# A transformer block with adaptive modulation on one core: attention's tail, the modulation and the first normalisations reordered

### What is the reference?

```python
mod = (_silu(L0_c) @ L0_wmod).reshape(L0_c.shape[0], 6, 1, -1)
sa, ca, ga, sb, cb, gb = (mod[:, i] for i in range(6))
ga = (2 * (ga >= 0) - 1) * jnp.maximum(jnp.abs(ga), 0.25)
gb = (2 * (gb >= 0) - 1) * jnp.maximum(jnp.abs(gb), 0.25)
h = _layernorm(x) * (1 + ca) + sa
# attention: q, k, v = h @ W + b; rope(q), rope(k); softmax over all keys,
# then the lower triangle of the weights; out = (weights @ v) @ Wo + bo
x = x + ga * attention(h)
h = _layernorm(x) * (1 + cb) + sb
# feed-forward: u = fwht(h * SU_ug); silu(u @ Wgate.T) * (u @ Wup.T);
# fwht(... * SU_dp) @ Wdown.T, with column scales
x = x + gb * ffn(h)
```

### Which lines change?

In attention's start, the split of the value weights goes ahead of the first evictions (ScalarE) and between the two rotations (VectorE), and the addition that ends the first keys' rotation goes from GpSimd to VectorE; the key projection of group 1 changes places with value tile 1, with the waits that go with it. In the first step of every group but the first, the transposes of one head go ahead of the projection. In the tail, output tiles 6 and 7 go into score banks, tile 6 goes behind the last transposes of the weights, the high parts of sequence 2's attention output go from VectorE to ScalarE's end, and their low parts to GpSimd's end. In `stage_project` the eight products of the modulation become two, put first on VectorE, and `evacuate(0)` goes ahead of `normalize(1)`.

```diff
             if m == 0:
-                return ((("v", 0, 0, 12), ("v", 1, 0, 12)), (("k", 1, 0, 12), ("v", 2, 0, 12)),
+                return ((("v", 0, 0, 12), ("k", 1, 0, 12)), (("v", 1, 0, 12), ("v", 2, 0, 12)),
                         (("v", 3, 0, 12),), (("q", 2, 0, 12),))[q]
...
         POOL_OT = {(13, 0): ((0, 0), (0, 1)), (13, 2): ((0, 2), (0, 3)), (14, 2): ((3, 0),), (15, 0): ((1, 0), (1, 1)),
-                   (15, 1): ((1, 2), (1, 3)), (15, 2): ((3, 1),), (15, 3): ((2, 0), (2, 1))}
+                   (15, 1): ((1, 2), (1, 3)), (15, 2): ((3, 1),)}
         POOL_X = {(13, 1): (0,), (13, 3): (1,), (14, 0): (2,), (14, 1): (3,), (14, 3): (4,), (15, 2): (5, 6), (15, 3): (7,)}
...
                 ht_hi, ht_lo = ot_parts[b] if kind == "o" else ht[b % 2]
-                out = {("k", 0): s_bank[2], ("v", 0): vo, ("v", 2): vo}.get((kind, m), pr)
+                out = {("k", 0): s_bank[2], ("v", 0): vo, ("v", 2): vo, ("o", 6): s_bank[0], ("o", 7): s_bank[1]}.get((kind, m), pr)
                 wt_hi, wt_lo = (wo_hi, wo_lo) if kind == "o" else (w_hi[w], w_lo[w])
...
                         pe.wait_ge(s["qk_free"], qk_freed("k", m - 1))
-                    elif (kind, m) == ("k", 1):
-                        pe.wait_ge(s["v_free"], 2)
                     elif (kind, m) == ("k", M - 1):
...
                         pe.wait_ge(s["qk_free"], qk_freed("qk"[m], M - 1))
+                    elif kind == "o" and m < 6:
+                        pe.wait_ge(s["o_free"], m)
                     elif kind == "o":
-                        pe.wait_ge(s["o_free"], m)
+                        pe.wait_ge(s["exp_done"], M * U)
                     elif kind == "k" and m:
...
                     elif (kind, m) == ("v", 1):
-                        pe.wait_ge(s["qk_free"], qk_freed("q", 1))
+                        pe.wait_ge(s["qk_free"], qk_freed("k", 1))
+                    elif (kind, m) == ("v", 3):
+                        pe.wait_ge(s["v_free"], 2)
                     elif (kind, m) == ("v", 2):
...
                     work = projections(m, q)
+                    if u0 and q == 0:
+                        probs_transposes(u0 - 1)
                     if work:
...
                         project(kind, i, lo, begun)
-                    if u0:
+                    if q:
                         probs_transposes(u0 - 1)
...
                         probs_transposes(u0 + 1)
-            project("o", 6, 0, 3 * KB)
             probs_transposes(M * U - 2)
             probs_transposes(M * U - 1)
+            project("o", 6, 0, 3 * KB)
             inv_transposes(M - 1)
...
             evac_norm(0, 3)
+            split_hi(2)
             act.wait_ge(s["bias_scaled"], 1)
...
             evac_qk(0, 1)
-            split_hi(2)
...
                         evac_qk(m + 1, 0)
-                    if q == 2 and m < M - 1:
+                    if q == (2 if m else 1) and m < M - 1:
                         evac_qk(m + 1, 1)
...
                 evac_probs(M * U - HG + h)
-            evac_inv(M - 1)
+            act.wait_ge(s["pr_done"], PROJECTED["k", M - 1])
+            act.wait_ge(s["ot_loaded2"], 16)
+            for kb in range(KB):
+                if kb == 1:
+                    evac_inv(M - 1)
+                nc.scalar.activation(ot_parts[2][0][:, kb, :], ot_raw[2][:, kb, :], ACT.Copy).then_inc(s["ot_hi_done2"], 1)
...
                     dve.wait_ge(s["o_added"], i - 1)
-                nc.vector.tensor_tensor(ht_f[:, i % 2, :], pr[:], gab[:, 2 * (i // NT), :], ALU.mult).then_inc(s["o_free"], 1)
+                out = s_bank[i - 6] if i >= 6 else pr
+                nc.vector.tensor_tensor(ht_f[:, i % 2, :], out[:], gab[:, 2 * (i // NT), :], ALU.mult).then_inc(s["o_free"], 1)
...
             rope_sin(0, 0)
+            split_lo(2)
             rope_swap(0, 1)
             rope_sin(0, 1)
-            split_lo(2)
+            dve.wait_ge(s["sin_done"], 2)
+            dve.wait_ge(s["cos_done"], 2)
+            dve.wait_ge(s["rotated"], 1)
+            nc.vector.tensor_tensor(qk_rot[:, 0, 1, :], qk_rot[:, 0, 1, :], qk_swap[:, 1, :], ALU.add).then_inc(s["rotated"], 1)
...
                             inverse(m - 1)
-                        else:
-                            add_v_bias(0)
                         if m < M - 1:
...
                         if m == 0:
-                            add_v_bias(1)
                             for tt in range(NT):
...
                             norm_aggregate(1)
+                            add_v_bias(0)
                     if q == 1:
                         if m == 0:
+                            add_v_bias(1)
                             normalize(1)
...
                             split_norm(b + 1, 2)
+                        if m == G + 1:
+                            constants()
                         if g == 2 and b < B - 2:
...
                             split_norm(1, 0)
-                            constants()
                     if q == 3:
...
                     if (m, q) == (15, 2):
-                        split_ot_hi(2, 0)
-                        split_ot_hi(2, 1)
                         add_output(3)
...
                         split_ot_hi(3, 2)
-                        split_ot_hi(2, 2)
-                        split_ot_hi(2, 3)
                         add_output(4)
-                        gate_output(5)
-                        add_output(5)
             inverse(M - 1)
+            gate_output(5)
+            add_output(5)
             gate_output(6)
...
                 rope_cos(0, which)
-                rope_add(0, which)
+                if which == 0:
+                    rope_add(0, which)
...
             split_ot_lo(3, 2)
-            split_ot_lo(2, 2)
-            split_ot_lo(2, 3)
+            for kb in range(KB):
+                split_ot_lo(2, kb)
...
                 if b == 0:
-                    act.wait_ge(s["modc_chain"], 2 + 2 * KB)
+                    act.wait_ge(s["modc_chain"], 4)
                 if b >= 2:
...
             normalize(0)
+            evacuate(0)
             normalize(1)
-            evacuate(0)
             normalize(2)
...
                 dve.wait_ge(s["modc_chain"], 2)
+                sign = t["cols"][:, R_SUU:R_SUU + KB].unsqueeze(2).to_broadcast([P, KB, B])
                 for n in (2, 3):
-                    for kb in range(KB):
-                        nc.vector.tensor_scalar(modc[:, n, kb, :], modc[:, n, kb, :], t["cols"][:, R_SUU + kb:R_SUU + kb + 1],
-                                                None, ALU.mult).then_inc(s["modc_chain"], 1)
+                    nc.vector.tensor_tensor(modc[:, n, :, :], modc[:, n, :, :], sign, ALU.mult).then_inc(s["modc_chain"], 1)
...
+            modulation()
             for tt in range(NT):
...
             gate_output(9)
-            modulation()
             shift_of(1)
```

### What did one profiled run look like?

One profiled execution on the slowest core, in us unless ns is written; L12 is line 12 of the kernel. 1 busy time (PEld: TensorE's weight loads), 2 busy tenths in 40 slices (PEclk: granted clock), 3 DMA queues, 4 the chain that ended last, 5 costly groups with the idle time before them and its releaser, 6 DMA issues.

```text
span 1068.4 us, 15235 instructions
## 1 busy us (share of the span) xinstructions
PE 998.4 (93%) x5505; PEld 747.9 (70%) x5505; DVE 660.0 (62%) x1082; ACT 433.8 (41%) x1022; POOL 337.8 (32%) x444
## 2 busy tenths in 40 slices
PE   4889999999999998695999999999999999999997
PEld 2655566566666665563788888888888888888885
DVE  5678787787777796986344344444444343444687
ACT  3378888888888874354111111111111111111000
POOL 1358588587796776462200000000000000000000
PEclk9899999999999998898999999999999999999999
DMA  8102300511202601510410100100101001000142
GB/s 321 70 1 90 129 12 11 184 45 66 74 12 94 203 2 60 188 49 1 158 40 21 40 20 0 40 21 1 59 1 40 20 1 40 21 1 1 40 138 79
DMA packets 29177, 63.83 MB, mean 60 GB/s; under 512 B 1752, under 2 KB 6172, under 8 KB 27568
## 3 DMA queue, kind: packets, MB, share of 16 engines
q1 hardware_dynamic: 26288, 56.55, 15.4%
q10 hardware_dynamic: 2688, 6.29, 1.6%
q0 software_dynamic: 128, 0.03, 0.0%
HBM read 47.11 MB, written 15.75 MB: 59 GB/s over the span
## 4 chain that ended last, share of the span: by engine, by line
PE 50%; DVE 1%; DMA 1%; issue 0%; SPq 0%; DVEq 0%
PE bank L1627 32%; PE bank L1645 16%; PE bank L1141 1%; DMA raw_ug<-in_L_ffn_W_gate 1%; PE bank L1149 1%; PE bank L1146 1%; DVE gab L1744 0%; DVE arena L1748 0%; DVE arena L1730 0%; DVE act_f L1700 0%; DVE arena L1733 0%; SPq L1589 0%; DVE pair_x_hi L1706 0%; SPq L1592 0%; DVEq L1747 0%
## 5 line engine op out<-in xcount | busy, mean ns | idle before, releaser
L915 DVE TENSOR_REDUCE neg_max<-bank 128x1 f32<-128x512 f32 x256 | 158.7, 681 | 60.8 <-PE bank L504 60.8
L1700 DVE SCALAR_TENSOR_TENSOR act_f<-bank,ffn_scale,act_f 128x512 f32<-128x512 f32 x64 | 48.0, 751 | 228.3 <-PE bank L1627 228.3
L684 ACT ACTIVATE probs<-bank,neg_max 128x512 f32<-128x512 f32 x256 | 174.5, 695 | 19.2 <-DVE neg_max L915 18.4
L1678 ACT ACTIVATE act_f<-bank,ffn_scale 128x512 f32<-128x512 f32 x64 | 44.1, 689 | 324.1 <-PE bank L1627 324.1
L665 ACT ACTIVATE probs_t<-bank 128x128 f32<-128x128 f32 (+3 forms) x256 | 106.0, 442 | 57.8 <-PE bank L528 57.1
L528 PEld LDWEIGHTS bank<-ident,probs 128*128 128x128 f32 x640 | 76.5, 142 | 69.3 <-issue 51.1
L528 PE MATMUL bank<-ident,probs 128*128 128x128 f32 x640 | 106.2, 281 | 4.9 <-ACT ht_f L635 2.6
L1719 DVE TENSOR_TENSOR arena<-bank,arena 128x512 f32<-128x512 f32 x112 | 77.2, 689 | 53.6 <-PE bank L1645 53.5
L1077 POOL TENSOR_SCALAR_AFFINE_SELECT probs_t<-probs_t 128x128 f32<-128x128 f32 x256 | 82.4, 332 | 87.7 <-ACT probs_t L665 86.0
L1645 PE MATMUL bank<-wdn_hi,pair_x_hi 128*128 128x512 f32 x256 | 103.4, 404 | 2.2 <-DVE gab L1744 2.2
L1627 PE MATMUL bank<-h_hi,wug_hi 128*128 128x512 f32 x256 | 101.4, 396 | 1.8 <-DVEq L1688 1.8
(11 more groups left out here) (226 smaller groups left out, 1814.6 us busy)
## 6 DMA issues: line engine op xcount, KB each, us to landing
tile_a<-in_L_attn_x SPq DMA_DIRECT2D x4, 1024.0 KB, 6.6
wdn<-in_L_ffn_W_down SPq DMA_DIRECT2D x4, 1024.0 KB, 4.7
tile_b<-in_L_wmod SPq DMA_DIRECT2D x4, 1024.0 KB, 5.9
wd_d<-wdn SPq DMA_DIRECT2D x4, 1024.0 KB, 9.0
raw_ug<-in_L_ffn_W_up SPq DMA_DIRECT2D x8, 512.0 KB, 3.8
raw_ug<-in_L_ffn_W_gate SPq DMA_DIRECT2D x8, 512.0 KB, 4.7
raw_dn<-wd_d SPq DMA_DIRECT2D x8, 512.0 KB, 3.4
attn_d<-attn_out SPq DMA_DIRECT2D x12, 256.0 KB, 2.0
```

The lines of the kernel that those rows point to most:

```text
L684: nc.scalar.activation(probs[:, u % HG, :], s_bank[u % HG][:], ACT.Exp, bias=neg_max[:, m % 2, u:u + 1], accum_out=row_sum[:, m % 2, u:u + ...
L915: nc.vector.tensor_reduce(neg_max[:, m % 2, u:u + 1], s_bank[h][:], AX.X, ALU.max, negate=True).then_inc(s["neg_max_done"], 1)
L1678: nc.scalar.activation(act_f[:, ib % 2, :], g_bank[ib % 2][:], ACT.Silu, scale=fs[:, 1, e * EB + ib:e * EB + ib + 1]).then_inc(s["silu_don ...
L1700: nc.vector.scalar_tensor_tensor(out=f, in0=u_bank[ib % 2][:], scalar=fs[:, 0, e * EB + ib:e * EB + ib + 1], in1=f, op0=ALU.mult, op1=ALU. ...
```

### How fast was the old version?

| what | value |
| --- | --- |
| median of 3 runs | 1067.55 us (1061.61 to 1068.24) |
| profiled execution, its own time | 1070.18 us |
| span of its trace | 1068.4 us |
| TensorE busy | 998.4 us (93%) |
| VectorE busy | 660.0 us (62%) |
| ScalarE busy | 433.8 us (41%) |
| GpSimd busy | 337.8 us (32%) |
| VectorE product of 128x512 in the rotation (line 774) | 0.69 to 1.03 us |
| ScalarE eviction of a transposed tile (line 665), mean of 256 | 0.442 us |
| granted TensorE clock, mean | 0.979 of full |

### Did it help?

Run time went down by 1.2%.

| | before | with the change |
| --- | --- | --- |
| median | 1066.18 us (1061.61 to 1068.24, 4 runs) | 1052.81 us (1052.51 to 1053.32, 4 runs) |
| ratio to before, 95% interval | | 0.9881 (0.9846 to 0.9915) |
| profiled execution, its span | 1070.18, 1068.4 us | 1053.32, 1051.6 us |
| TensorE busy, mean granted clock | 998.4 us, 0.979 | 990.7 us, 0.986 |

The medians differ by 13.4 us. The two traces differ by 16.8 us, because the profiled execution of before was one of its slower ones.

The account below looks back on a forecast made before the run. The prediction took TensorE to bound the kernel, busy 998 of 1068 us, with only gaps to close: 3 us (start) + 7 us (tail) + 7 us (projection stage) = 17 us, giving 1051 us, range 1043 to 1059 us.

Parts of the forecast that it names:

- The tail: In attention's tail, the seventh output tile no longer waits 4.44 us for VectorE, then runs slow: about 7 us saved.
- The projection stage: In the projection stage, two modulation products for eight and an earlier eviction remove TensorE's 6.45 us wait: about 7 us saved.
- The start: At attention's start, half of TensorE's 3.33 us wait for group 0's rotated keys and some slow clock: about 3 us saved.
- The slower case: At 15 later group starts, transposes ahead of the key projection wait for ScalarE evictions, 20 us in all: about 1070 us.

### Why the sum was right and its parts were not

The forecast was 1051 us, as 3 + 7 + 7 us saved in three gaps of TensorE, and 1052.81 us were measured, 13.4 us saved (15.0 us in a second measurement). The main cause is attention's tail: the seventh output tile no longer waits for VectorE to empty the one projection bank. With the tail put back alone the kernel took 1060.21 us, 7.1 to 7.4 us more than with the whole change, more than any other part.

- **The tail, forecast 7 us: right in mechanism, and nearly in size.** The wait of 4.44 us and the 0.63 us matmuls behind it went, and both came back when this part alone was put back (4.42 us and 0.63 us). The stretch from the last scores to the last addition was 6.6 us shorter than before, and 5.4 us shorter than with the tail alone put back. The rest of the 7.1 to 7.4 us lies behind the tail, most of it in the Hadamard transform, whose same code took 40.2 us at a mean granted clock of 0.83 instead of 37.3 us at 0.95; that the tail causes this is not shown.
- **The projection stage, forecast 7 us: the step that failed.** The prediction said that eight small modulation products hold VectorE for 6.57 us and that with two products VectorE's whole queue moves up by about 6 us. The duration was read as a cost of the products. It was the time in which GpSimd's additions, five of 1.24 to 1.31 us, ran beside them. With those additions cut to 8 columns (the bias is then left out of the other columns) the same eight products took 1.19 us. Moving the products did not remove the additions: the shifts and sums on VectorE that now ran beside them took 1.24 to 1.57 us in place of 0.15 and 0.69 us, a later wait of TensorE grew from 1.29 to 3.96 us, and one of 2.20 us was new, so that its waits in the stage fell only from 7.74 to 6.65 us. With the stage put back alone the kernel took 1054.63 us, so the part is worth 1.6 to 1.8 us; with the additions cut in the whole change the transform behind them starts 5.6 us earlier in the stage, and the time was 1050.04 us. The Trainium skill bears on this in "SBUF — State Buffer", Who interferes with whom: a VectorE instruction with two inputs in SBUF and a GpSimd instruction that reads SBUF contend, as does a copy or tensor-scalar form in a two-port mode with GpSimd, and the one that comes second is blocked for a whole instruction. The trace agrees for the shifts, which have two inputs (0.15 us alone, 1.26 us beside an addition of 1.29 us).
- **The start, forecast 3 us: the expected place gave nothing.** The prediction expected half of the wait of 3.33 us before the first scores back and saw that the moved weight split would meet GpSimd's first addition. That collision (the addition took 3.27 us) kept the wait at 3.1 to 4.2 us in the traces with the new start, and the addition on VectorE took 1.68 us where 0.7 to 1.0 us were expected. Instead a wait of 1.42 us for the normalisation went, which had not been in the sum. With the start put back the kernel took 1054.37 us; the rows show 1.7 to 1.8 us at a like clock.
- **The slower case: wrong in its sign.** The transposes ahead of the key projection were priced as 20 us of possible waits. ScalarE sets the pace of those steps, and getting its input earlier shortened the start of each later group by 0.1 to 0.4 us, 4.2 us in all, of which 2.3 us were lost again in two single steps. With this order put back the kernel took 1055.55 us, 2.5 to 2.7 us more.
- **The constants: not in the sum at all.** The diff moves three small operations on VectorE out of group 0, and the prediction passed over them. They held the row maxima of one step by 1.7 us at a place where TensorE had nothing else to do; here too most of the time was GpSimd's, for the longest took 1.30 us beside an addition of 1.29 us and 0.27 us in its new place. With them put back alone the kernel took 1056.92 us, 3.9 to 4.1 us more. In that trace TensorE waits 1.37 and 0.61 us again, which is 1.7 us of the difference; the rest lies in the later stages, 2.9 us of it in the Hadamard transform at 0.83 instead of 0.95, and its cause is not shown.

So the sum came out close by luck: the projection stage gave 5.2 to 5.4 us less than forecast, and two parts that were not counted as gains, the constants and the transposes, gave 1.7 and 1.9 us by the rows and 6.4 to 6.8 us by the times. A share of the gain also hangs on the clock. At a mean granted clock of 0.987 the kernel before took 1061.85 to 1062.53 us and the whole change 1052.56 to 1053.12 us, about 9 us apart; but 4 of the 29 runs of the kernel before beside the experiments were at that clock, and 5 of 8 of the whole change. That the change itself brings the higher clock more often is not shown.

### What carries over to other kernels?

A duration in the profile is not a cost before one has looked at what ran beside it: a VectorE operation on four columns that lasts as long as a GpSimd operation on 512 is waiting, and moving it moves the wait to its neighbour. A small operation on the list of an engine that others wait for is priced by its place: list every line that a diff moves, also those that look like housekeeping. And undo the parts one by one even when the total came out as forecast; here only one of three terms was right. Read each part in its own stretch of the trace as well as in the time: here stretches with the same code differed by 2.9 us with the granted clock.

### What did the runs show of the hardware?

- VectorE and GpSimd hold each other by whole instructions. A product on 128 x 4 elements had a median of 1.28 us beside GpSimd's additions of about 1.3 us and of 0.218 us beside short ones. Not every operation lengthened: with GpSimd adding from 429.30 to 435.18 us in the trace of the whole change, the gating product at 431.77 us, with one input in PSUM, took 0.67 us, and the statistics at 431.16 us, with a single input, took 0.69 us, as elsewhere. The page of the profile counts the held time as busy.
- The granted clock after a short wait is not settled by the wait. After 1.37 and 0.62 us of waiting the kernel before ran at a mean granted clock of 0.78 for the next 8 us, that is partly at the 1.2 GHz level:

```profile
70.30:78.20 7.90, 7.78 (x50) 5.01 (x50) 4.84 (x9) 6.23 (x16) 5.32 (x8) 0.78 0.01 3
```

  The kernel with only the constants put back had the same waits, 1.37 and 0.61 us, and stayed at the full 2.4 GHz level:

```profile
67.00:75.00 8.00, 7.38 (x62) 4.71 (x60) 6.21 (x10) 7.72 (x20) 7.34 (x10) 1.00 0.00 1
```

- The same program varies with the granted clock. The kernel before took from 1061.85 us, at a mean granted clock of 0.987, to 1069.94 us, at 0.977, beside one pair of experiments; the whole change took 1052.95 us at 0.987 and 1056.40 us at 0.980.
